# A ViT tower on eight cores: how the sum of the patch embedding is fed and ordered

**Profiler page.** How to read it: one execution, slowest core, us unless ns; L and a number is a source line. 1 busy time by engine, 2 the same in 40 slices (tenths; PEclk the granted TensorE clock), 3 DMA queues, 4 the chain that set the end, 5 groups by cost and what they waited for, 6 DMA issues and landing times.

```text
span 172.6 us, 3638 instructions; the slowest of 8 cores (170.7 to 172.6 us)
## 1 busy us (share of the span) xinstructions
PE 165.8 (96%) x1352; PEld 149.0 (86%) x1352; DVE 88.3 (51%) x342; ACT 71.2 (41%) x278; POOL 2.7 (2%) x12
## 2 busy tenths in 40 slices
PE   7899999999899999999999999999999999999993
PEld 4669879998679889879999999999788699999992
DVE  2046755649566666766656464647777620110010
ACT  3023229355325423127465646779111234434330
POOL 5000000000000000000000000000000000000000
PEclk9999999999999999999999999999999999999999
DMA  5999999999999999810479998999610000000000
GB/s 131 253 312 322 339 330 331 335 339 324 353 339 328 343 336 345 304 42 0 130 213 291 313 333 290 361 301 310 232 66 0 0 6 0 4 0 2 0 4 12
DMA packets 6138, 35.69 MB, mean 207 GB/s; under 512 B 676, under 2 KB 1128, under 8 KB 5096
## 3 DMA queue, kind: packets, MB, share of 16 engines
q1 hardware_dynamic: 6120, 35.45, 62.8%
HBM read 35.39 MB, written 0.05 MB: 205 GB/s over the span
## 4 chain that ended last, share of the span: by engine, by line
PE 83%; DVE 10%; DMA 2%; issue 2%; ACT 1%; DVEq 0%
PE ps L614 23%; PE ps L652 22%; PE ps L656 14%; PE ps L381 3%; PE ps L376 3%; DMA shared<-patches_dram 2%; PE ps L390 2%; PE ps L572 2%; PE ps L445 2%; PE ps L468 2%; PE ps L488 2%; DVE st L929 2%; PE ps L419 1%; DVE xhat L923 1%; DVE h L1225 1%
## 5 line engine op out<-in xcount | busy, mean ns | idle before, releaser
L652 PEld LDWEIGHTS ps<-xm,ring 128*128 128x128 f32 x392 | 56.1, 191 | 2.2
L652 PE MATMUL ps<-xm,ring 128*128 128x68 f32 x392 | 55.8, 262 | 0.0
L614 PE MATMUL ps<-ring,actT 128*68 128x192 f32 x244 | 53.5, 327 | 0.0
L381 PE MATMUL ps<-filler 128*128 128x256 bf16 x203 | 28.2, 283 | 1.8 <-POOL filler L878 1.1
L614 PEld LDWEIGHTS ps<-ring,actT 128*68 128x68 f32 x244 | 28.0, 141 | 2.0 <-DVE actT L1202 0.2
L656 PE MATMUL ps<-xlow,ring 128*128 128x136 f32 x196 | 29.1, 287 | 0.0
L381 PEld LDWEIGHTS ps<-filler 128*128 128x128 bf16 x203 | 20.1, 103 | 6.6 <-DVE mv L930 2.1
L656 PEld LDWEIGHTS ps<-xlow,ring 128*128 128x128 f32 x196 | 25.0, 190 | 0.1
L807 ACT ACTIVATE gate<-ps,bias_of 128x68 f32<-128x68 f32 x65 | 15.9, 315 | 18.5 <-PE ps L652 18.4
L1225 DVE SCALAR_TENSOR_TENSOR h<-ps,cw,h 68x192 f32<-68x192 f32 x21 | 8.6, 410 | 24.6 <-PE ps L614 24.6
L834 ACT ACTIVATE actT<-ps,bias_of 128x68 f32<-128x68 f32 x48 | 10.8, 324 | 14.7 <-PE ps L652 14.6
(11 more groups left out here) (204 smaller groups left out, 165.0 us busy)
## 6 DMA issues: line engine op xcount, KB each, us to landing
ring<-W_dram SPq DMA_DIRECT2D x24, 864.0 KB, 24.7
ring<-W_dram SPq DMA_DIRECT2D x8, 1152.0 KB, 9.7
p_l<-p_l_dram SPq DMA_DIRECT2D x1, 955.0 KB, 10.8
p_l<-p_l_dram SPq DMA_DIRECT2D x1, 905.0 KB, 28.3
shared<-patches_dram SPq DMA_DIRECT2D x2, 390.0 KB, 4.7
p_l<-p_l_dram SPq DMA_DIRECT2D x1, 595.0 KB, 7.7
ring<-W_dram SPq DMA_DIRECT2D x1, 576.0 KB, 20.4
p_m<-p_m_dram SPq DMA_DIRECT2D x1, 368.0 KB, 8.9
```

The lines of the kernel that those rows point to most:

```text
L381: pe.matmul(ps[:, bank, 0:256], filler[:, 0:128], filler[:, :], start=True, stop=True)
L614: last = pe.matmul(y_of(L, e), actT[:, U % ACT_BUFS, k * T:(k + 1) * T], wd[k], start=(b == 0), stop=(b == m["down"] - 1))
L652: last = pe.matmul(hid[:, i * T:(i + 1) * T], wu[i], xm[:, :], start=(at == 0), stop=(at == n_up - 1))
```

**Old kernel.**

| | before |
|---|---|
| time, median of 3 runs | 173.39 us (173.12 to 175.07) |
| time of the profiled execution | 174.35 us |
| span of its slowest core, core 2 | 172.6 us |
| spans of cores 0 to 7 | 171.2, 170.7, 172.6, 170.8, 171.4, 171.1, 171.0, 170.9 us |
| granted TensorE clock of cores 0 to 7 | 0.999 or 1.000 each |
| busy on core 2 | PE 165.8 us (96%), VectorE 88.3 us (51%), ScalarE 71.2 us (41%) |
| chain that ended last, by engine | PE 83%, DVE 10%, DMA 2%, issue 2%, ACT 1% |
| in it, the transfer of the patches | 2% |

**Task.**

```python
patches = extract_patches(x, PATCH)                  # 16 patches of 768 values per image
h = jnp.einsum('bnd,ed->bne', patches, W) + b        # 192 columns
h = jnp.concatenate([jnp.broadcast_to(cls_tok, (h.shape[0], 1, h.shape[2])), h], axis=1)
h = h + _L0_attn_ref(_layernorm(h, axis=-1), ...)
```

**Change tried.** The patches come in three transfers, of three, two and one chunk, each with a semaphore of its own. Ahead of the second and of the third part TensorE runs two fillers. The bias and the class token come as two rows by a transfer of ScalarE's queue into the last two partitions of a new tile, whose other 126 rows VectorE zeroes in two operations; their product opens the sum, where it used to close it. The third transfer of the first queue holds the identity alone, and TensorE waits for it after the sum. The gate bias of a mixture takes its left side from the identity, where it took `ind`.

```diff
+PARTS, BUSY_PARTS = (0, 3, 5), 2
-    "p_tok": [("ind", 128, T), ("tokb", 128, D), ("ident", 128, 128)],
+    "p_tok": [("ident", 128, 128)],
+        rows = sb("rows", [128, T + D])
...
-            half = IN_CH // 2
-            for f in range(2):
-                sp.dma_start(patches[:, f * half:(f + 1) * half, :],
-                             A["patches"][:, f * half:(f + 1) * half, :]).then_inc(patches_in[f], 16)
+            for f, c in enumerate(PARTS):
+                part = slice(c, (PARTS + (IN_CH,))[f + 1])
+                sp.dma_start(patches[:, part, :], A["patches"][:, part, :]).then_inc(patches_in[f], 16)
             sp.dma_start(packs["p_tok"][:, :], A["p_tok"][:, :]).then_inc(packed["p_tok"], 16)
...
                 keep_busy(14, 7)
                 o = ps[0:T, Y_BANK, 0:D]
+                pe.wait_ge(rows_loaded, 16)
+                pe.wait_ge(rows_zeroed, 2)
+                pe.matmul(o, rows[:, 0:T], rows[:, T:T + D], start=True, stop=False)
                 for c in range(IN_CH):
-                    if c % (IN_CH // 2) == 0:
-                        pe.wait_ge(patches_in[c // (IN_CH // 2)], 16)
-                    pe.matmul(o, patches[:, c, D:D + T], patches[:, c, 0:D], start=(c == 0), stop=False)
+                    if c in PARTS:
+                        if c:
+                            keep_busy(BUSY_PARTS, 7)
+                        pe.wait_ge(patches_in[PARTS.index(c)], 16)
+                    last = pe.matmul(o, patches[:, c, D:D + T], patches[:, c, 0:D], start=False, stop=(c == IN_CH - 1))
+                last.then_inc(tok_psum, 1)
                 pe.wait_ge(packed["p_tok"], 16)
-
-                pe.matmul(o, V["ind"], V["tokb"], start=False, stop=True).then_inc(tok_psum, 1)
...
-                        pe.matmul(ps[0:T, G_BANK, 0:E], V["ind"], V[f"gwb{L}"], start=True, stop=False)
+                        pe.matmul(ps[0:T, G_BANK, 0:E], ident[:, 0:T], V[f"gwb{L}"], start=True, stop=False)
...
+            sc_.dma_start(rows[126:128, :], A["rows"][:, :]).then_inc(rows_loaded, 16)
             sc_.wait_ge(filler_set, 1)
...
+            for r in (slice(0, 96), slice(96, 126)):
+                dve.memset(rows[r, :], 0.0).then_inc(rows_zeroed, 1)
```

More of the change, by code:

```diff
@@ L237, in build_tower @@
         packed = {p: sem("loaded_" + p) for p in PACKS}
-        patches_in = [sem(f"patches_in{f}") for f in range(2)]
+        rows_loaded, rows_zeroed = sem("rows_loaded"), sem("rows_zeroed")
+        patches_in = [sem(f"patches_in{f}") for f in range(len(PARTS))]
         w_loaded = [sem(f"w_loaded{u}") for u in range(UNITS)]
@@ L1336, in layout @@
                for c in range(CORES)]
-    ind = np.zeros((128, IMAGES, SEQ), f)
+    ind = np.zeros((2, IMAGES, SEQ), f)
     ind[0, :, 1:] = 1
     ind[1, :, 0] = 1
[L1340 to L1343, removed]
+    tokb = np.stack([I["L0_tok_b"], I["cls_tok"].reshape(D)])
     S["ident"] = np.eye(128, dtype=f)
@@ L1408, in layout @@
     S["same_q"], S["same_k"] = mA, mB
-    O = {}
+    O = {"rows": np.concatenate([ind.reshape(2, T), tokb], 1)}
     for p, items in PACKS.items():
```

**Outcome.** The kernel needs nearly the same time, 0.42% less.

The changed kernel takes 172.92 us (median of 18 runs, 172.38 to 173.23), the kernel before 173.71 us in 18 runs made beside it (173.03 to 175.07). The ratio is 0.9958, with a 95% interval of 0.994 to 0.9976: faster by 0.4%, or 0.7 us (0.0042 of 173.71).

A forecast was written before the change was run, and what follows sets the result against it. The prediction took the slowest core's start of the first statistics, plus a fixed chain of about 162.7 us, as the bound. It counted some 0.6 us of a late core's roughly 1 us gain: 172.8 us, range 171.7 to 173.8.

The forecast's parts named there:

- The tower behind the embedding is a chain of fixed length: Everything after the first statistics: each core's span is that start plus about 162.7 us, so only the slowest core's start counts.
- A late core makes the slowest core of part of the executions: Core 2, patch products at 0.34 us after 0.68 us idle: bias product fills the idle time, such cores expected less often.
- A core on which the rate rises in mid-sum: Core 2's patch sum, if TensorE speeds up midway: statistics start near 8.8 us instead of 9.84, slowest core gains about 1 us.
- A core that waits for the second half of its patches: Core 5, waiting 1.11 us: 6 of 8 instructions leave the path behind the last arrival, about 1.0 us gained.
- The bias product counts as two of the instructions behind the last arrival: End of core 5's patch sum: no bias product left there, part of the 6 of 8 instructions and about 1.0 us gained.
- A core without waits: Core 0, hardly waiting: the bias product only moves and four fillers of 0.11 us are added, 0 to 0.4 us lost.
- VectorE's two zeroings: VectorE in the opening: the two added zeroings fall into its idle time (7.92 us).
- The sum: Whole kernel: some 0.6 us of the late core's roughly 1 us gain counted, giving 172.8 us.
- The rival: Patch sum staying at the low rate, with four slow fillers (0.9 us): statistics at 10.1 us or later, 174.3 us; no chance given.

**Why the prediction was right.**

The main cause of the gain is the move of the bias product from the end of the sum to its head, with a small transfer of its own. With this move alone, the patches still in two parts and no fillers between them, the kernel took 173.26 us beside 174.35 us of before (ratio 0.9944, 0.9925 to 0.9963). Two things come of it. The product fills idle time of TensorE ahead of the first patches, and the late cores vanish: 31 of 352 cores in the kernel before, over two chips, had a span at least 1.0 us over the median core, and none of 232 in the changed kernel. In the three traces that hold such a core, TensorE stayed at the low rate through the whole patch sum; the others are counted by their spans alone. And the product leaves the path behind the last arrival, which took the median core from 171.1 to 170.6 us on the one chip where both were measured.

How much each brings depends on how often a core is late. Filling the idle time alone, with three more opening fillers, gave a ratio of 0.9966 on the chip with 23 late cores in 176; leaving the product out alone, with the idle time left open, gave 0.9968 on the chip with 8 in 176, where the changed kernel gave 0.9964.

Point by point:

- **The tower behind the embedding is a chain of fixed length, about 162.7 us.** It held. In the changed kernel core 0 starts its statistics at 7.88 us and has a span of 170.6 us, core 2 has 7.44 and 170.1 us, and core 7 of a second profiled execution 8.60 and 171.2 us. Over the 16 cores of both executions the difference is 162.6 to 162.9 us; in the kernel before it was 162.5 us on core 5 and 162.7 or 162.8 us on the other two that the forecast read. Only the first 10 us had to be explained.
- **A late core makes the slowest core of part of the executions, and the moved product fills its gap.** It held, and was timid. The forecast was "less often"; in 29 executions of the changed kernel no core is late, where 23 of 44 executions of before had one. Filling the gap with three more fillers in the kernel before, which computes nothing more and takes nothing off the path, already gave a ratio of 0.9966 and brought late cores from 23 of 176 to 2 of 88. Leaving the gap open and taking only the bias product away left 7 of 96. Whether it is the gap itself that holds the rate down, or only that less work was done by then, these runs do not tell apart, as each fills the gap with work.
- **A core on which the rate rises in mid-sum starts its statistics near 8.8 us.** It held: the latest seen in two profiled executions of the changed kernel is 8.61 us, against 9.84 us on the late core before.
- **A core that waits for the second half of its patches gains about 1.0 us, as 6 of 8 instructions leave the path.** The size fits the cores it was made for, and the mechanism only in part. Before, three cores were at the high rate by about 5 us and waited 0.99 to 1.16 us for the second half; their statistics start at 8.29 to 8.73 us. After, four cores in two profiled executions were at the high rate by about 5 us, and theirs start at 7.42 to 7.57 us. But these did not wait for the third part at all: what bounds them is TensorE's own work. And most cores speed up later, so the median core gained 0.5 us on the one chip where both were measured and 0.6 us between the two profiled executions (the median of the eight spans went from 171.05 to 170.45 us).
- **The bias product counts as two of the instructions behind the last arrival, about 0.34 us at the high rate.** This term was under-sized, by a wait that the forecast did not name. With the product left out, and nothing else changed, the median core fell by 0.5 us. The closing product waits for the transfer of its own tiles, which stands behind the patches on the queue; core 6 of the kernel before shows it:

```profile
7.64 0.54 PE L393 MATMUL ps<-p_tok 128*68 128x192 f32 x2 [0.32 <-DMA p_tok<-p_tok_dram]
```

- **A core without waits loses 0 to 0.4 us by the four fillers.** The traces fit this without settling it. Core 1 before, whose rate rose near 6.3 us (an estimate from 3.03 us for its twelve patch instructions), starts its statistics at 8.07 us; core 4 of the second profiled execution after, whose rate rose near 6.2 us (from 1.94 us for its first six), at 8.20 us. Without the fillers the kernel took 172.91 us, on another chip than the 173.00 us of the changed one, and the ratios' intervals meet (0.9908 to 0.9948 and 0.9943 to 0.9986).
- **VectorE's two zeroings fall into idle time.** They held: they run from 0.86 us on for 0.66 us, and the product that needs them starts at 4.06 us.
- **The sum.** The forecast counted 0.6 us of gain from 173.39 us, with a likeliest time of 172.8 us. Measured were 0.7 us by the ratio, from 173.71 us, and 172.92 us. That level of before was 0.3 us above the three runs that the forecast had; the gain was 0.1 us under-sized, and the two errors partly cancelled, which is luck. The forecast also put the whole gain on the executions with a late core. The upper nine times of before have a median of 174.39 us and the lower nine 173.25 us, against 172.92 us after: 1.5 us gained in the upper ones, where 1 us was forecast, and 0.3 us in the lower ones, where nothing was.
- **The rival, a core that stays at the low rate and pays for the fillers as well (174.3 us).** The changed kernel never showed it, but the mechanism exists: with the three parts and their fillers alone, the gap left open, one core started its statistics at 10.72 us with a span of 173.4 us, and the kernel took 174.71 us beside 174.35 of before. By the forecast's own terms its time was a little low: a start at 10.1 us gives a span of 172.8 us, and the profiled execution before took 1.75 us more than its span, which makes 174.5 us.

The three parts by themselves are not a gain: they made that kernel slower (ratio 1.0023, 1.0002 to 1.0044). Besides the late cores, the closing product then waited 0.36 to 0.79 us on four cores for its own transfer, which stood behind the patches on the queue. With the two rows in a small transfer on another queue, their product starts between 3.98 and 4.07 us on every traced core of the kernels that have it, right behind the opening fillers.

What the clock does here is told by the time from one instruction's start to the next. On core 2 after the change the 14 opening fillers take 0.21 us each (1.10 to 4.06 us) and the two ahead of the last part 0.11 us each (6.59 to 6.81 us). In the kernel before, the patch instructions take 0.33 us each on core 2 (twelve from 4.95 to 8.85 us) and 0.17 us each on core 5 (six from 6.91 to 7.94 us):

```profile
8.85 0.85 PE L393 MATMUL ps<-p_tok 128*68 128x192 f32 x2
...
7.94 0.49 PE L393 MATMUL ps<-p_tok 128*68 128x192 f32 x2
```

A step by a factor of about two is the step between 1.2 and 2.4 GHz. The Trainium skill, in "TensorE: Matmul & The Clock Gate", section "What's actually happening", says that TensorE's default state is throttled and that activity releases it. The traces agree: every core opens slowly, and the three traced cores that sped up last (near 9 to 10 us, against about 7 us at the latest in the traces where the gap was filled) all had an idle gap of 0.66 to 0.96 us ahead of the first patches. The run that does nothing but fill this gap, 17 fillers for 14, brought the late cores from 23 of 176 to 2 of 88.

**What to carry to other kernels.**

When a kernel is timed by its slowest core, read the opening of every core and not of one, and count how often a core is late: here it was one core in eleven, which put one into 23 of 44 executions. Useful work that needs no late data is better placed ahead of a sum, in the time that the first transfer leaves idle, than behind the last arrival. Give it a small transfer of its own: left behind the bulk, its data arrived last and the wait only changed its name. Splitting a transfer into smaller parts did not pay here while what follows the last part was itself not ready. What it brings once that is ready stays open: the median core fell by 0.2 us with three parts for two, and the intervals of the two ratios overlap.

**What the hardware showed unexpectedly.**

The granted clock does not show the low rate of the opening. Core 2 of the kernel before, at the low rate through the whole patch sum, has a granted clock of 1.00 in each of these stretches (columns: stretch, then busy time and instructions of PE, PEld, DVE, ACT and POOL, granted clock, DMA share, GB/s):

```profile
1.10:4.30 3.20, 3.17 (x14) 1.94 (x14) 0.78 (x8) 1.12 (x2) 1.68 (x5) 1.00 0.70 176
4.30:7.00 2.70, 2.05 (x7) 1.56 (x8) 0.00 (x0) 0.00 (x0) 0.00 (x0) 1.00 0.98 233
7.00:9.30 2.30, 2.30 (x9) 1.72 (x8) 0.00 (x0) 0.00 (x0) 0.00 (x0) 1.00 0.93 278
9.30:12.00 2.70, 2.42 (x18) 1.43 (x17) 1.90 (x10) 0.63 (x2) 0.00 (x0) 1.00 1.02 313
```

The first stretch holds the 14 fillers at 0.21 us each, the next two hold patch instructions at 0.33 us, and the last one holds fillers at 0.11 us as well, all at the same granted clock. Here the time from start to start of one known instruction is the measure.

The rate also does not rise at a fixed time. With the same 14 fillers from 1.10 us on, it rose between about 4 and about 7.5 us after the span's start on most traced cores, and not before about 9 us on the three late ones. The late ones had idled 0.66 to 0.96 us ahead of their first patches, but such an idle time was not always harmful: in the kernel with the three parts alone core 5 idled 0.66 us and core 2 0.61 us, and both ran their first six patch instructions in 1.19 us. The number of late cores in the kernel before also differed between the two chips, 23 of 176 cores on one and 8 of 176 on the other.
